# A two-layer decoder on one core: loads from two queues and in another order, row maxima in one copy, epsilon added by GpSimd

## The edit

- The first weights, masks and tables are issued by ScalarE's queue, while SyncE's queue loads x. Small tables that were loads of their own are joined. x and the context rows `xo` of batches 0 to 3 are issued ahead of the feed-forward's weights; the byte masks have their own, later step. The later weights come in ten groups, each with its semaphore, at most two groups in flight.
- `mx` holds one copy of the maxima; `pick` has eight matrices instead of three, one for each row, and each 512-column matmul that added maxima becomes four of 128 columns.
- The addition of epsilon ahead of each layer norm's power goes from VectorE to GpSimd.
- All orders are new. PE_ORDER has 117 matmuls of zeros instead of 140: 45 instead of 57 up to the middle, 72 instead of 83 in the stages of the end.

```diff
 PE_ORDER (first stages)
-l0_qkv.0:0*9 l0_qkv.1:2 bias.0:0 l0_S0.0:46 l0_S1.0:02*2 l0_S0.1:46 l0_S1.1:02*1 l0_mx.0:4 l0_P0.0:64*4
+l0_qkv.0:0*9 l0_qkv.1:2 l0_S0.0:46 l0_S1.0:02*2 bias.0:2 l0_mx.0:4*10 l0_P0.0:60*2 l0_P1.0:24 l0_S0.1:60
...
 SP_ORDER (first steps)
-load.0 load.1 load_x.0 load.2 load_x.1 w_gu.0 w_dn.0 load.3 load_x.2 w_l1.0 w_decay.0 load_x.3 w_c.0 w_m.0
+load.0 load.1 load_x.0 load.2 load_x.1 load.3 load_x.2 load_x.3 w_gu0.0 w_gu1.0 w_dn.0 w_scale.0 w_qv1.0 w_o1.0
+w_decay.0 w_qkc.0 w_vgc.0 w_m.0 load_m.0 load_m.1 load_m.2 load_m.3
...
 @block.sync, stage "load"
-                    sp.dma_start(xa[u][:, 0:D], ...).then_inc(xt_loaded[u], 16)
-                    if enters(SP_STEPS, w, stage, "load"):
-                        load_first(w)
-                    sp.dma_start(xa[u][:, D:3 * D], ...).then_inc(in_loaded[u], 16)
+                    if enters(SP_STEPS, w, stage, "load"):
+                        sp.dma_start(xa[u][:, 0:D], ...).then_inc(keys_loaded, 16)
+                        sp.dma_start(small[:, :], t["small"]).then_inc(first_loaded, 16)
+                        sp.dma_start(w_v0[:, :, :], by_rows("w_v0")).then_inc(first_loaded, 16)
+                        sp.dma_start(xa[u][:, D:3 * D], ...).then_inc(in_loaded[u], 16)
+                    else:
+                        sp.dma_start(xa[u][:, :], t["xa"][w.batch]).then_inc(in_loaded[u], 16)
...
 @block.gpsimd
-                if layer == "c_rms":
-                    nc.gpsimd.tensor_scalar(st[w.u][:, 10:11], st[w.u][:, 12:13], RMS_EPS, None, ALU.add)...
+                of, eps = (12, RMS_EPS) if layer == "c_rms" else (9, LN_EPS)
+                nc.gpsimd.tensor_scalar(st[w.u][:, 10:11], st[w.u][:, of:of + 1], eps, None, ALU.add)...
...
 @block.scalar
+            nc.scalar.dma_start(w_qk0[:, :, D:2 * D], cols[:, :, D:2 * D]).then_inc(keys_loaded, 16)
+            nc.scalar.dma_start(w_qk0[:, :, 0:D], cols[:, :, 0:D]).then_inc(first_loaded, 16)
+            nc.scalar.dma_start(tables[:, 0:640], ...).then_inc(masks_loaded, 16)
+            nc.scalar.dma_start(tables[:, 640:2176], ...).then_inc(early_loaded, 16)
+            nc.scalar.dma_start(w_p0[:, :, :], ...).then_inc(early_loaded, 16)
+            nc.scalar.dma_start(ident_p0[:, :], ...).then_inc(early_loaded, 16)
...
             def max_rows(w, stage):
-                for i in range(4):
-                    ins = nc.scalar.activation(mx[w.u][:, i, :], at_bank(slot)[:, 0:128], ACT.Copy, scale=row4[:, i:i + 1])
+                nc.scalar.activation(mx[w.u][:, :], at_bank(slot)[:, 0:128], ACT.Copy).then_inc(bank_free[slot], 1)
...
 @block.vector
-                link(nc.vector.bn_aggr(st[u][:, 8:10], st[u][:, 0:6]))
-                nc.vector.tensor_scalar(st[u][:, 10:11], st[u][:, 9:10], LN_EPS, None, ALU.add).then_inc(var_ready[u], 1)
+                nc.vector.bn_aggr(st[u][:, 8:10], st[u][:, 0:6]).then_inc(var_ready[u], 1)
...
 @block.tensor, keys0 (keys_x and keys16 alike)
-                for g in range(4):
-                    nc.tensor.matmul(bank(slots, g), group(pick, g)[:, k, :], flat(mx[u], g, 0, 4), ...)
+                for i in range(4):
+                    for g in range(4):
+                        nc.tensor.matmul(bank(slots, g)[:, 128 * i:128 * i + 128], group(pick, g)[:, 4 * k + i, :], group(mx[u], g)[:, :], ...)
```

More of the change, by code:

```diff
@@ new lines @@
+f_xT.3:4 l0_V0a.4:5 l0_V0b.4 l0_V1a.4 l0_V1b.4 c_S0.2:26 f_gu0.3:0 f_gu1.3:4 m_b.1:5 l0_S0.5:26 l0_S1.5:04 l0_o.4:2 c_mx.2:3 f_o.3:6 c_P0.2:02 x0_S0.4:46
+c_V0a.2:0 l1_xT.3:1 c_V0b.2 x0_S1.4:24 l0_mx.5:1 l1_qkv.3:6 c_kv.4:1 m_o.1:0 x0_mx.4:2 l1_P0.3:46 x0_P0.4:20 c_o.2:4 l1_V0a.3:5 l1_V0b.3 x0_P1.4:62 x0_V0.4:0
+l1_o.3:1 l0_P0.5:46 l0_qkv.6:2 m_xT.2:1 x0_V1.4 l0_P1.5:46 m_a.2:1 c_xT.3:0 l0_V0a.5:2 l0_V0b.5 c_qg.3:3 l0_S0.6:46 l0_V1a.5 l0_V1b.5 f_xT.4:3 c_S0.3:04
+f_gu0.4:2 f_gu1.4:6 l0_S1.6:04 l0_o.5:7 c_mx.3:6 f_o.4:2 c_P0.3:06 x0_S0.5:42 m_b.2:0 c_V0a.3:1 c_V0b.3 l1_xT.4:0 x0_S1.5:64 l1_qkv.4:2 c_kv.5:0 m_o.2:1
@@ new lines @@
+l0_S1.11:04 l0_o.10:2 c_mx.8:3 f_o.9:6 c_P0.8:02 x0_S0.10:46 l1_xT.9:0 c_V0a.8:1 c_V0b.8 x0_S1.10:24 m_b.7:0 l1_qkv.9:6 c_kv.10:1 m_o.7:0 l0_mx.11:2
+x0_mx.10:3 l1_P0.9:46 x0_P0.10:20 c_o.8:4 l1_V0a.9:5 l1_V0b.9 x0_P1.10:62 l1_o.9:0 x0_V0.10:1 l0_P0.11:46 x0_V1.10 l0_qkv.12:2 m_xT.8:0 l0_P1.11:46 c_xT.9:1
+l0_V0a.11:0 l0_V0b.11 l0_S0.12:24 m_a.8:1 c_qg.9:6 l0_V1a.11 l0_V1b.11 f_xT.10:7 c_S0.9:24 f_gu0.10:6 f_gu1.10:1 l0_S1.12:24 c_mx.9:0 l0_o.11:6 f_o.10:7
+m_b.8:6 c_P0.9:02 x0_S0.11:46 l1_xT.10:0 c_V0a.9:1 c_V0b.9 x0_S1.11:24 l1_qkv.10:6 c_kv.11:0 m_o.8:1 l0_mx.12:2 x0_mx.11:3 l1_P0.10:46 x0_P0.11:20 c_o.9:4
@@ new lines @@
+l1_V0a.10:5 l1_V0b.10 x0_P1.11:62 l0_P0.12:04 l1_o.10:6 m_xT.9:7 x0_V0.11:2 x0_V1.11 l0_qkv.13:6 l0_P1.12:02 l0_V0a.12:4 l0_V0b.12 c_xT.10:5 l0_S0.13:60
+m_a.9:5 c_qg.10:2 f_xT.11:3 l0_V1a.12 l0_V1b.12 c_S0.10:60 f_gu0.11:2 f_gu1.11:5 l0_S1.13:60 l0_o.12:4 c_mx.10:5 f_o.11:2 c_P0.10:64 x0_S0.12:02 m_b.9:6
+c_V0a.10:7 c_V0b.10 l1_xT.11:6 x0_S1.12:40 l1_qkv.11:2 c_kv.12:6 m_o.9:7 x0_mx.12:4 l1_P0.11:02 x0_P0.12:46 c_o.10:0 l1_V0a.11:1 l1_V0b.11 x0_P1.12:24
+l1_o.11:6 l0_mx.13:7 m_xT.10:1 x0_V0.12:0 x0_V1.12 l0_P0.13:24 l0_qkv.14:6 m_a.10:1 c_xT.11:0 l0_P1.13:24 c_qg.11:0 l0_S0.14:62 f_xT.12:1 l0_V0a.13:0
@@ new lines @@
+x0_P0a.2 x0_P0b.2 l1_n.1 x0_P1a.2 x0_P1b.2 m_xT.0 l0_P0a.3 l0_P0b.3 c_rms.1 m_a.0 l0_P1a.3 c_xn.1 l0_P1b.3 l0_qv.4 c_xT.1 x0_ln.2 c_qg.1 f_xT.2 f_gu0.2
+f_gu1.2 c_mx.1 l0_ln.3 c_P0a.1 c_P0b.1 l1_xT.2 l1_q.2 m_b.0 c_kv.3 x0_mx.3 x0_P0a.3 x0_P0b.3 l1_n.2 x0_P1a.3 x0_P1b.3 l0_mx.4 m_xT.1 c_rms.2 l0_P0a.4 c_xn.2
+l0_P0b.4 l0_qv.5 c_xT.2 m_a.1 x0_ln.3 l0_P1a.4 l0_P1b.4 f_xT.3 c_qg.2 f_gu0.3 f_gu1.3 m_b.1 c_mx.2 l0_ln.4 c_P0a.2 c_P0b.2 l1_xT.3 l0_mx.5 l1_q.3 c_kv.4
+x0_mx.4 x0_P0a.4 x0_P0b.4 l1_n.3 x0_P1a.4 x0_P1b.4 l0_P0a.5 l0_P0b.5 c_rms.3 l0_qv.6 m_xT.2 c_xn.3 l0_P1a.5 c_xT.3 l0_P1b.5 m_a.2 c_qg.3 x0_ln.4 f_xT.4
@@ new lines @@
+l0_S1b.2 f_o.0 x0_S0a.1 f_ln.0 x0_S0b.1 l0_mx.2 x0_S1a.1 x0_S1b.1 x0_mx.1 l1_kv.0 l1_P0a.0 l1_P0b.0 l1_o.0 l1_ln.0 x0_t.1 x0_n.1 x0_r.1 l0_k.3 l0_S0a.3
+l0_S0b.3 l0_t.2 l0_n.2 c_S0a.0 c_S0b.0 c_mx.0 f_gu0.1 f_gu1.1 l0_o.2 l0_S1a.3 l0_S1b.3 f_o.1 x0_S0a.2 f_ln.1 x0_S0b.2 l0_mx.3 x0_S1a.2 x0_S1b.2 x0_mx.2
+l1_kv.1 c_t.0 c_n.0 l1_P0a.1 l1_P0b.1 mask.4 c_o.0 c_ln.0 l1_o.1 x0_t.2 l1_ln.1 m_a.0 x0_n.2 m_b.0 x0_r.2 l0_k.4 l0_t.3 l0_n.3 l0_S0a.4 l0_S0b.4 c_S0a.1
+c_S0b.1 c_mx.1 f_gu0.2 f_gu1.2 l0_o.3 l0_S1a.4 l0_S1b.4 f_o.2 l0_mx.4 f_ln.2 x0_S0a.3 x0_S0b.3 c_t.1 x0_S1a.3 c_n.1 x0_S1b.3 l1_kv.2 x0_mx.3 mask.5 m_o.0
@@ new lines @@
+l0_S0b.9 m_b.5 l0_t.8 c_S0a.6 c_S0b.6 l0_n.8 c_mx.6 f_gu0.7 f_gu1.7 l0_S1a.9 l0_o.8 l0_S1b.9 f_o.7 l0_mx.9 f_ln.7 x0_S0a.8 x0_S0b.8 c_t.6 x0_S1a.8 c_n.6
+x0_S1b.8 l1_kv.7 x0_mx.8 mask.10 m_o.5 l1_P0a.7 l1_P0b.7 m_ln.5 c_o.6 c_ln.6 l1_o.7 x0_t.8 l1_ln.7 x0_n.8 x0_r.8 l0_k.10 m_a.6 m_b.6 l0_S0a.10 l0_S0b.10
+l0_t.9 l0_n.9 c_S0a.7 c_S0b.7 c_mx.7 f_gu0.8 f_gu1.8 l0_S1a.10 l0_o.9 l0_S1b.10 f_o.8 l0_mx.10 f_ln.8 x0_S0a.9 x0_S0b.9 c_t.7 x0_S1a.9 c_n.7 x0_S1b.9 l1_kv.8
+x0_mx.9 mask.11 m_o.6 l1_P0a.8 l1_P0b.8 m_ln.6 c_o.7 c_ln.7 l1_o.8 x0_t.9 l1_ln.8 x0_n.9 x0_r.9 l0_k.11 l0_S0a.11 m_a.7 l0_S0b.11 m_b.7 l0_t.10 c_S0a.8
@@ L132 @@
+l1_P0b.15 c_t.14 c_n.14 l1_o.15 l1_ln.15 m_o.13 m_o.12 c_o.14 m_ln.13 m_ln.12 c_ln.14 c_S0a.15 c_S0b.15 c_mx.15 m_a.14 m_b.14 c_t.15 c_n.15 m_o.14 c_o.15
+m_ln.14 c_ln.15 m_a.15 m_b.15 m_o.15 m_ln.15
 """
@@ L234, in decoder_kernel @@
         w_m, w_b = sb("w_m", [128, KT, MW]), sb("w_b", [128, D])
-        bc_p0, bc_v1, bc_o1 = (sb(n, [128, D]) for n in ("bc_p0", "bc_v1", "bc_o1"))
+        ident_p0, bias_l1 = sb("ident_p0", [128, 128 + D]), sb("bias_l1", [128, 2 * D])
+        ident, bc_p0 = ident_p0[:, 0:128], ident_p0[:, 128:128 + D]
+        bc_v1, bc_o1 = bias_l1[:, 0:D], bias_l1[:, D:2 * D]
         small = sb("small", [128, 48])
@@ L242, in decoder_kernel @@
         key_bias, iota8, b_v0, minus_half = small[:, 24:25], small[:, 26:34], small[:, 34:36], small[:, 37:38]
-        row4 = small[:, 38:42]
-        ident, identb = sb("ident", [128, 128]), sb("identb", [128, 128], u16)[:, :].bitcast(bf16)
-        causal_kq, alibi_qk = (sb(n, [128, 4, 128], u16)[:, :, :].bitcast(bf16) for n in ("causal_kq", "alibi_qk"))
-        pick = sb("pick", [128, 3, 128], u16)[:, :, :].bitcast(bf16)
+        tables = sb("tables", [128, 2176], u16)
+        identb = tables[:, 0:128].bitcast(bf16)
+        alibi_qk, causal_kq = (tables[:, first:first + 512].bitcast(bf16).rearrange("p (a n) -> p a n", a=4) for first in (128, 640))
+        pick = tables[:, 1152:2176].bitcast(bf16).rearrange("p (a n) -> p a n", a=8)
         decay = sb("decay", [128, H1, 128])
@@ L265, in decoder_kernel @@
         scales = hidden[:, 1:U, :].rearrange("p u n -> p (u n)")
-        nm, nh, mx = per_u("nm", [128, H0]), per_u("nh", [128, 128], bf16), per_u("mx", [128, 4, 128], bf16)
+        nm, nh, mx = per_u("nm", [128, H0]), per_u("nh", [128, 128], bf16), per_u("mx", [128, 128], bf16)
         st, ix = per_u("st", [128, 40]), per_u("ix", [128, 8], u32)
```

(161 more changed lines are left out.)

234 lines of the change are left out of this document (100 added, 134 removed).

## The computation

```python
# x, ctx: [16, 128, 256]; for each of 16 batches, post-norm after every part:
x = layernorm(x + attn0(x))        # 32 heads of 8, causal, ALiBi, softmax
x = layernorm(x + xattn0(x, ctx))  # 8 blocks of 16 channels; softmax over 256
x = layernorm(x + ffn0(x))         # 256 -> 704 gate/up, silu, -> 256
x = layernorm(x + attn1(x))        # 16 heads, decay mask, no softmax
x = layernorm(x + xattn1(x, ctx))  # RMS norm, 16 heads, key mask, softmax, gate
x = layernorm(x + mixture(x))      # linear + 8 low-rank experts, top 2
```

## The kernel as it stood

| | us |
|---|---|
| median of 3 runs (lowest, highest) | 790.73 (790.52, 792.68) |
| the profiled execution: time, span | 790.76, 789.0 |
| TensorE matmuls busy | 746.4 (95%) |
| TensorE weight loads busy | 566.1 (72%) |
| VectorE busy | 594.2 (75%) |
| ScalarE busy | 350.3 (44%) |
| GpSimd busy | 104.1 (13%) |

### Profiler output for the unedited kernel

The page is one execution under the profiler, slowest core; times in us unless marked ns, Lnnn a source line. Parts: engine busy times, 40 slices in busy tenths (PEclk is TensorE's granted clock), DMA queues, the critical chain, the costliest instruction groups (busy, mean ns, idle before and its releaser), DMA issues.

```text
span 789.0 us, 24308 instructions
## 1 busy us (share of the span) xinstructions
PE 746.4 (95%) x10399; PEld 566.1 (72%) x10416; DVE 594.2 (75%) x1375; ACT 350.3 (44%) x737; POOL 104.1 (13%) x220
## 2 busy tenths in 40 slices
PE   6789999999999999999999999999999999988986
PEld 5457677777777787787778777787777777676753
DVE  1957578797878888797969879787886978777545
ACT  1333635446363535546353544527353554633330
POOL 3101101111121101111110101112110111111001
PEclk9999999999999999999999999999999999999999
DMA  6920010010101010010101001010100100000000
GB/s 188 365 94 2 3 31 20 12 39 10 49 9 49 8 28 31 2 49 10 49 8 49 10 6 46 9 49 8 49 10 22 36 3 1 10 1 9 1 1 21
DMA packets 19994, 27.55 MB, mean 35 GB/s; under 512 B 6320, under 2 KB 14384, under 8 KB 19760
## 3 DMA queue, kind: packets, MB, share of 16 engines
q1 hardware_dynamic: 19888, 25.99, 10.2%
HBM read 23.89 MB, written 2.10 MB: 33 GB/s over the span
## 4 chain that ended last, share of the span: by engine, by line
PE 83%; ACT 6%; DVE 5%; issue 3%; SPq 1%; DMA 1%; POOL 1%; POOLq 0%; ACTq 0%; DVEq 0%
PE psum L842 18%; PE psum L835 11%; PE psum L1074 10%; PE psum L954 8%; PE psum L877 5%; PE psum L902 4%; PE psum L869 4%; PE psum L969 3%; ACT pb L531 3%; PE psum L856 3%; PE psum L828 3%; PE psum L910 2%; PE psum L893 2%; PE psum L921 2%; ACT mx L524 2%
## 5 line engine op out<-in xcount | busy, mean ns | idle before, releaser
L640 DVE TENSOR_REDUCE nm<-psum 128x8 f32<-128x1024 f32 (+1 forms) x160 | 189.3, 1213 | 24.8 <-PE psum L856 18.9
L476 POOL TENSOR_TENSOR st<-st,small 128x1 f32<-128x1 f32 x112 | 62.7, 560 | 621.9 <-DVE st L650 620.6
L1074 PEld LDWEIGHTS psum<-xt,w_gu 128*128 128x128 f32 x704 | 79.8, 192 | 7.0 <-issue 6.1
L1074 PE MATMUL psum<-xt,w_gu 128*128 128x128 f32 x704 | 82.8, 277 | 0.4 <-DVE nm L640 0.3
L531 ACT ACTIVATE pb<-psum,small 128x1024 f32<-128x1024 f32 x64 | 69.1, 1111 | 29.7 <-PE psum L856 26.9
L531 ACT ACTIVATE pb<-psum 128x1024 f32<-128x1024 f32 x64 | 62.4, 1022 | 36.0 <-PE psum L885 36.0
L524 ACT ACTIVATE mx<-psum,small 128x128 bf16<-128x128 f32 x192 | 54.7, 370 | 49.5 <-PE psum L1044 49.2
L681 DVE STREAM_TRANSPOSE kz<-psum 128x512 f32<-128x512 f32 x48 | 34.1, 711 | 30.3 <-PE psum L969 23.8
L580 ACT ACTIVATE kz<-psum 128x512 f32<-128x512 f32 (+1 forms) x32 | 15.7, 490 | 90.4 <-PE psum L1074 90.4
L954 PE MATMUL psum<-pb,v 128*32 128x128 f32 x1536 | 51.7, 276 | 3.4 <-ACT pb L531 2.3
L954 PEld LDWEIGHTS psum<-pb,v 128*32 128x32 f32 x1536 | 39.1, 109 | 15.4 <-issue 10.8
(11 more groups left out here) (135 smaller groups left out, 1397.4 us busy)
## 6 DMA issues: line engine op xcount, KB each, us to landing
xo<-in_xo SPq DMA_DIRECT2D x16, 512.0 KB, 5.2
xa<-in_xa SPq DMA_DIRECT2D x16, 256.0 KB, 2.8
xa<-in_xa SPq DMA_DIRECT2D x16, 128.0 KB, 2.1
out<-xs SPq DMA_DIRECT2D x16, 128.0 KB, 1.7
w_gu<-in_w_gu SPq DMA_DIRECT2D x1, 1408.0 KB, 9.4
decay<-in_decay SPq DMA_DIRECT2D x1, 1024.0 KB, 10.3
w_dn<-in_w_dn SPq DMA_DIRECT2D x1, 768.0 KB, 10.9
w_qk<-in_w_qk SPq DMA_DIRECT2D x2, 256.0 KB, 3.1
```

What stands on the lines that cost most here:

```text
L476: by_root = nc.gpsimd.tensor_tensor(st[w.u][:, 11:12], st[w.u][:, 10:11], minus_half, ALU.pow)
L640: nc.vector.tensor_reduce(dst, at_bank(s).rearrange(dims, **kw), AX.X, ALU.max, negate=True).then_inc(bank_free[s], 1)
L1074: ins = nc.tensor.matmul(at_bank(s)[:, 128 * a:128 * a + 128], w_gu[:, k, first + 128 * a:first + 128 * a + 128], xt[u][:, k, :], start=(k ...
```

## Measured

New time over old: 0.9925, so faster.

| | before | after |
|---|---|---|
| median, us | 790.67 | 785.60 |
| lowest, highest, us | 790.52, 792.68 | 784.08, 785.63 |
| profiled execution: time, span, us | 790.76, 789.0 | 785.62, 783.8 |
| TensorE matmuls busy, us | 746.4 | 743.4 |
| ScalarE busy, us | 350.3 | 308.2 |

The ratio of the means is 0.9925, 95% interval 0.9905 to 0.9945: faster by 0.75% (the medians differ by 5.1 us, 0.64%). The forecast was 786.7 us.

The account below looks back on a forecast made before the run. The prediction took TensorE to bound the middle, busy in 294.43 of 300 us at full clock. It summed 790.7 - 7 (start and tail) - 2 (latency) + 6 (split) = 787.7, less perhaps 1 for the order: 786.7 us, range 777 to 800.

Parts of the forecast that it names:

- The start: Second query/key/value product, waiting 5.29 us for its x tile: x of batch 1 loaded earlier gives 4 to 6 us back.
- Start and tail together: Head and tail of the run: earlier loads plus fewer zero matmuls, counted together as minus 7 us.
- The fewer matmuls of zeros: 12 fewer in the head, 11 in the tail: at most 5 us where real work fills the slot, counted as 2 us.
- The middle: TensorE-bound stretch: minus 2 us from shorter maxima-to-exponentials latency; splitting four matmuls into sixteen costs 2 to 12 us, estimated 6.
- The strongest way to the other side: Sixteen short matmuls at over 30 ns each: middle loses 23 us, about 804 us; slower by over 0.3%: chance 0.32.
- Epsilon: Layer norms: 96 tiny additions go from VectorE to GpSimd, ahead of its 560 ns power; under 1 us on the path.
- 53 us of an engine with slack: ScalarE loses three of four 370 ns maxima copies per stage: 53 us of slack, about 1.1 us of latency.
- The retuned order: The new order of stages gives perhaps 1 us more, taking the forecast from 787.7 to 786.7 us.
- The sum: All terms added: 790.7 - 7 - 2 + 6 = 787.7, then perhaps 1 us for the order: 786.7 us.

## Afterwards

### Why the time fell by 5.1 us, and where the forecast's terms were off

**The main cause.** Added up part by part from the kernel before, the loads carry the result: with the new loads alone the kernel took 786.7 us against 791.3 us before, a gain of 4.6 us by the medians and 3.9 us between the traces, the latter all ahead of the first feed-forward. With the one copy and epsilon on GpSimd on top it took 786.2 us; the new stage orders on top of that gave 785.6 us. The new orders moved the gain to another place. Cut at the first feed-forward of batch 0 and of batch 14, they made the tail 5.9 us shorter (99.4 to 93.5 us, with 11 fewer matmuls of zeros) and the head 5.9 us longer (61.7 to 67.6 us), with the middle 0.6 us shorter. Against before, the changed kernel is 5.6 us shorter in the tail, 0.8 us in the middle and 1.2 us longer in the head.

The parts depend on each other. The one copy is the condition of the new orders: with four copies and all else as in the changed kernel, the middle took 638.3 instead of 622.8 us, the tail 96.3 instead of 93.5 us and the whole 802.8 us. The new orders alone made the kernel 13.7 us slower (804.6 us). Under the old orders copy and epsilon together were worth 0.5 us, which these runs don't separate from noise. The loads, worth 4.6 us under the old orders, gave only 1.8 us under the new ones with four copies (804.6 to 802.8 us, with epsilon's move in it). I did not try the orders of the tail and the middle one by one, so which moved stage carries the tail stays open.

**The start: 4 to 6 us back from earlier loads.** The mechanism was right: with the new loads alone the head fell from 66.4 to 62.5 us and the kernel took 786.7 us. In the changed kernel it did not survive. VectorE's new order scales the feed-forward's weights ahead of batch 1's maxima and reaches that stage at 21.95 us instead of 31.43 us, and the new load order lands the scales at 29.3 us, no earlier than before (about 29.8 us): 7.3 us of VectorE's wait, 3.7 us of TensorE's gap, and half clock behind it. It takes both orders: with the new loads and the old stage orders VectorE waited 1.0 us. Moving the feed-forward's loads between those of the first batches took 7.3 us off (778.3 us) with nothing else changed; 1.6 us of that lies outside this wait, most of it a clock that rose earlier, which the runs don't explain. The forecast priced the arrival of x and left out the scales, whose consumer moved forward while they did not, though the diff shows the load order. Of its steps this one failed furthest.

**Start and tail together: minus 7 us.** It was minus 4.4 us: plus 1.2 up to the first feed-forward and minus 5.6 from that of batch 14 on. Most of the term had been put on the start, and all of it came from the tail. The fewer matmuls of zeros, counted as 2 us, can't be told apart from the rest of the orders: in the tail they are 2.0 us less of busy time, out of 5.6 us.

**The middle: minus 2 us from shorter latency, plus 6 us for the split.** The split cost 0.3 us over the whole run (32.1 to 32.4 us busy), and about 0.01 us for each of 80 stages from start to next start. This term was mis-sized. Its upper bound came from sixteen 32x32-tile matmuls that advanced in 0.36 us, and that time holds more than their issue: in the kernel after, the sixteen 128-column pieces are followed by a stage of the same tile shape 0.22 or 0.23 us after their start, but by one of another shape after 0.33 to 0.36 us. See this timeline of the kernel after:

```profile
86.29 0.40 PE L886 MATMUL psum<-mx,tables 32*128 32x128 bf16 x16
86.52 1.12 PE L895 MATMUL psum<-qt,kz 32*128 32x128 f32 x32
...
92.71 0.40 PE L886 MATMUL psum<-mx,tables 32*128 32x128 bf16 x16
93.04 1.13 PE L826 MATMUL psum<-w_o,at 128*128 128x256 f32 x4
```

About 0.1 us belongs to the change of shape, which the four wide matmuls paid as well: in the kernel before they took 0.21 us to a stage of the same shape and 0.32 to 0.36 us to another. The Trainium skill ("TensorEngine Tiling (Array Packing)", "Key Properties") says that changing the tiling mode drains the array; the 0.33 us against 0.22 us agree with that, though the trace shows only the delay. The middle in all gave minus 0.8 us where the two terms had made plus 4.

**The strongest way to the other side: over 30 ns for each short matmul, 0.5 us for a stage of sixteen.** It did not happen; the stage took 0.22 us to the next one of its shape.

**Epsilon: under 1 us on the path.** Right: with epsilon back on VectorE the kernel took 785.4 us against 785.6.

**The copy as "53 us of an engine with slack".** The total was too high: 144 copies times 370 ns makes 53 us, but they overlap, and the group's busy time fell by 42.3 us (54.7 to 12.4 us), ScalarE's by 42.1 us. As a price it was misleading. Under the old orders the copies' removal gave almost nothing, as an engine with slack would have it; under the new ones it was worth 17.2 us, mainly because two layers' copies stand in a row ahead of TensorE's next stage: TensorE waited 12.0 us for them in the middle with four copies, 1.6 us with one.

**The retuned order: perhaps 1 us more.** With all else new, the new stage orders took 0.6 us off (786.2 to 785.6 us). The forecast did not see that this hung on the copy, and that the same orders would cost 16 us with four copies (786.7 to 802.8 us, with epsilon's move in it).

**The sum.** The 786.7 us came out 1.1 us high. Start and tail gave 2.6 us less than their term; the middle came out 4.8 us better than its two terms; the 1 us for the order has no place of its own. Within the first term the head was some 6 us worse than forecast and the tail some 4 us better. That these errors nearly cancelled was luck. The time was forecast well; the path to it was not.

### What to carry to other kernels

When loads are reordered, price both sides: what lands earlier, and when the first consumer of every other load now comes to it, in that engine's own order. A shorter operation on an engine with slack may be worth nothing under one static order and be the condition of another, so judge an order and the durations that it was made for together. Cut two traces at the same stages and compare head, middle and tail before naming a cause; equal totals (786.2 and 785.6 us here) came from different places.

### What the runs showed of the hardware

- Sixteen bf16 matmuls of 128 columns with a weight load each, on 32-row tiles, took the array about as long as four of 512 columns: 0.22 to 0.23 us against 0.21 us to the next stage of the same shape, with 214 ns for one instead of 374 ns.
- In one place of the run with four copies a gap of 1.14 us was followed by slower matmuls (3.46 us against 2.02 us for the same sixteen), with a granted clock of 0.66 over 5 us from there. In the changed kernel the gap at the same place was 0.56 us, and the clock did not fall.
- The same gap of 2.97 us at the same place of two kernels that differ in load order alone was followed by half clock for different times: ten matmuls of zeros behind it took 4.26 us in one and 2.91 us in the other.
- Switching from matmuls on 32x128 tiles to another tile shape added about 0.1 us: 0.33 us instead of 0.22 us from the start of the last sixteen on the old shape to the start of what follows.
- An addition on a 128x1 column took 221 ns on GpSimd and 153 ns on VectorE; to move 96 of them changed the kernel by no more than the runs resolve (785.6 and 785.4 us).
